# Weight exponentials two blocks apart, output products three ticks later

## The diff under test

An ffn task's first output piece may now stand from tick 17 after its last unit's ticks, where it was 14; in the last batch it stays at 14. And the exponential of a half's query weights stands at least two blocks after that of its key weights, where it was one. `lay_side_work` lays all side work from these numbers, so other pieces, the loads and the stores can take other places as well.

```diff
+OUT_TICKS = (17, 14)
@@ lay_side_work
                 if kind == "ffn" and step == 0 and part == 0:
                     done = max(UNIT_OF[task[1], s, task[2]] for s in range(STAGES))
-                    ready = max(ready, KT * (done + 1) + 14)
+                    ready = max(ready, KT * (done + 1) + OUT_TICKS[task[1] == NB - 1])
@@ weigh_gap
     first = gap_of(end(task, f"dist_{'kq'[side]}{half}")) + 1
     if side:
-        first = max(first, weigh_gap(task, half, 0) + 1)
+        first = max(first, weigh_gap(task, half, 0) + 2)
     return next((gap for gap in range(first, first + WEIGHED_AFTER) if full(gap)), first)
```

## What the kernel has to compute

```
h = layernorm(x); q, k, v = split(h @ qkv_w.T)            # 16 heads of 16
q_weights = exp(q_dists * inv_var)                        # distance to 16 centers per head
k_weights = exp(k_dists * inv_var)
logits = einsum('bihs,bjhs,hs->bijh', q_weights, k_weights, amplitudes)
x = x + softmax(logits / temp) @ v @ out_w.T              # the output product
h = layernorm(x); mix each token with the one before it (mu_r, mu_k)
x = x + sigmoid(xr @ W_r.T) * (relu(xk @ W_k.T)**2 @ W_v.T)
```

## The kernel as it stood

| | |
|---|---|
| time, median of 3 | 2211.49 us (2211.25 to 2212.5) |
| profiled execution, its own time | 2213.16 us |
| its span | 2211.4 us |
| TensorE matmul (PE) busy | 2150.8 us, 97% |
| ScalarE (ACT) busy | 2004.3 us, 91% |
| VectorE (DVE) busy | 899.6 us, 41% |
| GpSimd (POOL) busy | 388.7 us, 18% |
| chain that ended last | PE 75%, ACT 20%, DVE 3%, issue 1%, DMA 1% |
| DMA | 193.03 MB, mean 87 GB/s |
| mean granted TensorE clock | 0.997 |

### One profiled run, no edit

One profiled execution on the slowest core, in us unless ns is written; L12 is line 12 of the kernel. 1 busy time (PEld: TensorE's weight loads), 2 busy tenths in 40 slices (PEclk: granted clock), 3 DMA queues, 4 the chain that ended last, 5 costly groups with the idle time before them and its releaser, 6 DMA issues.

```text
span 2211.4 us, 47575 instructions
## 1 busy us (share of the span) xinstructions
PE 2150.8 (97%) x20452; PEld 910.5 (41%) x20452; DVE 899.6 (41%) x1868; ACT 2004.3 (91%) x2194; POOL 388.7 (18%) x490
## 2 busy tenths in 40 slices
PE   7999999999999999999899999999999999999998
PEld 5434444344444444444344444433333434334445
DVE  5244444534344444444434443321134234213335
ACT  3899999999999999999799999999999999999995
POOL 0334433442111122244202110200000000000001
PEclk9999999999999999999999999999999999999999
DMA  6556435453232233445306222312103130211111
GB/s 178 151 132 159 132 108 135 133 146 97 81 92 85 61 118 85 116 120 130 118 20 152 85 64 78 68 58 59 37 23 78 47 73 27 56 33 37 42 39 39
DMA packets 176455, 193.03 MB, mean 87 GB/s; under 512 B 88640, under 2 KB 108480, under 8 KB 176224
## 3 DMA queue, kind: packets, MB, share of 16 engines
q1 hardware_dynamic: 166960, 174.96, 28.9%
q0 software_dynamic: 7168, 14.69, 2.9%
q10 hardware_dynamic: 2096, 0.14, 0.1%
HBM read 99.03 MB, written 75.94 MB: 79 GB/s over the span
## 4 chain that ended last, share of the span: by engine, by line
PE 75%; ACT 20%; DVE 3%; issue 1%; DMA 1%; SPq 0%; POOL 0%; DVEq 0%; POOLq 0%
PE ps_pv L809 33%; PE ps_scores L790 22%; ACT probs L1126 20%; PE ps_step L837 16%; PE ps_step L854 2%; PE ps_scores L822 1%; PE ps_scores L827 1%; DMA x_ffn<-x 0%; DMA attn<-attn_kept 0%; PE ps_step L816 0%; PE ps_scores L832 0%; PE ps_scores L831 0%; DVE first_stats L1370 0%; DVE prep_stats L1336 0%; DVE prep_a L1290 0%
## 5 line engine op out<-in xcount | busy, mean ns | idle before, releaser
L1126 ACT ACTIVATE probs<-ps_scores 128x1024 f32<-128x1024 f32 x2048 | 1928.5, 1048 | 142.6 <-PE ps_scores L790 138.8
L809 PE MATMUL ps_pv<-probs,vals 128*32 128x512 f32 (+1 forms) x8832 | 1068.8, 574 | 4.3 <-DVE o_raw L1498 2.2
L790 PE MATMUL ps_scores<-q_aug,k_aug 49*128 49x512 f32 x4096 | 723.3, 441 | 30.2 <-ACT probs L1126 17.1
L790 PEld LDWEIGHTS ps_scores<-q_aug,k_aug 49*128 49x128 f32 x4096 | 334.2, 185 | 680.2 <-ACT probs L1126 640.4
L809 PEld LDWEIGHTS ps_pv<-probs,vals 128*32 128x32 f32 x8832 | 304.9, 141 | 287.3 <-issue 180.6
L1261 POOL TENSOR_TENSOR packed<-qk 32x512 f32<-32x512 f32 x224 | 236.1, 1054 | 16.9
L1256 POOL DMA_DIRECT2D packed<-qk x224 | 112.6, 508 | 718.0 <-DVE qk L1431 684.7
L1637 DVE RECIPROCAL den_all<-den_all 128x128 f32<-128x128 f32 x252 | 223.4, 923 | 0.9
L1266 POOL TENSOR_TENSOR k_act<-k_act 128x512 f32<-128x512 f32 x28 | 29.7, 1062 | 1019.2 <-DVE k_act L1434 1019.2
L1498 DVE COPY o_raw<-ps_pv 128x512 f32<-128x512 f32 x64 | 44.3, 692 | 394.0 <-PE ps_pv L809 394.0
L837 PE MATMUL ps_step<-h_t,wqkv 128*32 128x256 f32 x1600 | 106.0, 382 | 0.0
(11 more groups left out here) (212 smaller groups left out, 1027.7 us busy)
## 6 DMA issues: line engine op xcount, KB each, us to landing
k_aug<-k_parts SPq DMA_DIRECT2D x128, 192.0 KB, 4.3
q_aug<-q_parts SPq DMA_DIRECT2D x128, 192.0 KB
k_parts<-parts SPq DMA_DIRECT2D x32, 512.0 KB, 3.5
q_parts<-parts SPq DMA_DIRECT2D x32, 512.0 KB, 3.7
packed<-qk POOLq DMA_DIRECT2D x224, 64.0 KB, 2.9
x_ffn<-x SPq DMA_DIRECT2D x18, 512.0 KB, 4.1
k_parts<-parts SPq DMA_DIRECT2D x32, 256.0 KB, 4.2
q_parts<-parts SPq DMA_DIRECT2D x32, 256.0 KB, 4.5
```

Of the source, the lines that this page charges most:

```text
L790: mm = pe.matmul(ps_scores[:, g % RING, e, :], k_aug[rows, s % 2, pair, kt * P:(kt + 1) * P], q_aug[rows, u % 2, pair, :], start=True, sto ...
L809: mm = pe.matmul(ps_pv[32 * c:32 * c + 32, at], vals[:, s % 2, kt, :, c], probs[:, tick % PROB_SLOTS, c, at], start=(kt == 0), stop=(kt == ...
L1126: act.activation(probs[:, tick % PROB_SLOTS, 2 * pair:2 * pair + 2, :], ps_scores[:, g % RING, :, :], ACT.Exp).then_inc(probs_ready, 1)
```

## Measured

New time over old: 0.9958, so close to no change.

| | before | after |
|---|---|---|
| time, median of 6 | 2211.65 us (2211.16 to 2212.5) | 2202.35 us (2201.83 to 2203.1) |
| ratio, 95% interval | | 0.9958 (0.9945 to 0.997) |
| profiled execution, its own time | 2213.16 us | 2203.10 us |
| its span | 2211.4 us | 2201.1 us |
| PE busy, ACT busy | 2150.8, 2004.3 us | 2149.0, 2003.5 us |

A forecast was written before the change was run, and what follows sets the result against it. TensorE and ScalarE were taken to run in lockstep without slack where the change acts. From 2211.5 us, 5 for the stall and 1.5 for the spacing of weight exponentials came off: 2205 us, range 2199 to 2213.

The forecast's parts named there:

- The stall as the main term: Second batch's first output product: products wait 5.85 us for the load of attn, ScalarE sits idle 7.42 us.
- Removing all of it is worth about 7.1 us: Wait for attn at 1066.67 to 1072.12: ScalarE's idle time over a plain block's, about 7.1 us if all goes.
- So I count on 5 us: Gain counted at that wait: 5 us, since the load also moves three ticks back, perhaps behind the query loads.
- The three ticks, 6.2 us more for the load: Outside the last batch, output products become eligible three ticks later, at 2.06 us a tick: 6.2 us.
- Of two neighbours the second finds no room: Weight exponentials in neighbouring ScalarE blocks: 0.61 us each, room 0.33; spacing returns about 0.3 us per pair, 1.5 us taken.
- The strongest way to the other side: Attn or query load behind K and V loads: fresh 6 to 8 us stall, about 2216 us; slower by over 0.2%: 0.15.

## Afterwards

### Why the prediction was right, and where its sizes were off

The prediction said 2205 us, range 2199 to 2213, faster as the likeliest: it came to 2202.35 us. That the middle was only 2.7 us off is in part luck: it put the stall 3 us too low and the spacing of the weight exponentials 1.5 us too high, and these errors work against each other.

**The stall as the main term: right.** It said that the second batch's first output product stalls on the load of attn and that the change takes this away. The main cause of the measured gain is that stall: TensorE waited 5.85 us there, and the wait is gone. With that load and the load of x beside it alone moved ahead in SyncE's order, and the work of the other engines as before, the wait was gone too. The two blocks of the stall (a block is three exponentials on ScalarE) fell from 14.64 to 6.66 us, 8.0 us, and the kernel from 2212.3 to 2206.9 us only, as a later load had become late. With the store of the statistics also moved ahead and the stores of the values put behind, the kernel took 2205.95 us, and 2204.5 us in the execution that was profiled, against 2212.0 us.

**"Removing all of it is worth about 7.1 us": a little low.** ScalarE's idle time was counted (7.42 less 0.33), and not the late block behind it. After the wait the granted clock was 0.51 for five microseconds, 1.2 GHz, and the matmuls of that stretch took 5.82 us where the same ones took 3.61 us later: 2.2 us on top of the wait. TensorE had been idle for most of the six microseconds before that. The Trainium skill, "TensorE: Matmul & The Clock Gate", Part 1, names these two states, half clock after idling and full clock after work; by that rule a long wait costs more than itself, and the trace agrees, 8.0 us for a wait of 5.85.

**"So I count on 5 us": the term that was mis-sized.** The stall was worth 8.0 us and went as a whole. The prediction let the load fall behind the query loads, because it moved three ticks back in SyncE's order. It left at 1050.97 instead of 1066.67, 11.8 us earlier against the unit that follows, ahead of all of them. A place in the order is not a time: the load stands five ticks, some 10.3 us, ahead of its products there, and it left 17.6 us ahead, as SyncE runs ahead of the ticks until a wait holds it. What held it before was the store of the finished unit, which waited for VectorE to take four reciprocals and scale the unit. In the new layout the layernorm statistics and the split of weights no longer stand between the reciprocals, the scaling begins 16.1 us after the unit's sums are copied out and not 21.5, and no other store stands between it and the load. The Trainium skill, "DMA: Bandwidth & Descriptors", Anatomy of one DMA — SWDGE (gpsimd) path, says that a wait for a semaphore happens on the issuing sequencer and not in the DMA engines; by that rule one store that waits holds every transfer behind it, and the trace agrees: before, SyncE issues nothing from 1032.5 to 1057.22 us, then fourteen transfers one behind the other in 9.3 us, and the load of attn is the fifteenth. With only the statistics moved back on VectorE, and their store with them, the kernel took 2207.7 us, with the wait down to 2.2 us: that order was a part of it, and the stores ahead of the load the rest.

**The three ticks, 6.2 us more for the load: right, and a third of what it got.** In the kernel before, TensorE was free for the products at 1066.27 us, where its wait began, 1.5 us after the start of the unit of the stall; in the kernel after, it takes them 7.7 us after that unit's start, 6.2 us later. The load left 0.4 us too late for even a start and now leaves 17.6 us ahead: 18.0 us, of which 6.2 are the products' and 11.8 the load's own. The load took 5.45 us from issue to the first product, so by these numbers either share would have been about enough; no run parts them. With the products' ticks alone in the change, and all side work laid out from them, the kernel took 2203.0 us, the same ratio, 0.9958, as the whole change.

**"Of two neighbours the second finds no room", 1.5 us: wrong.** The term was for two weight exponentials of ScalarE in neighbouring blocks. With only these put two blocks apart the kernel took 2212.06 us against 2212.32, ratio 0.9998 (0.9988 to 1.0008). In the kernel before, the block with the second weight exponential was late, 3.34 us (321.26 to 324.60), but the next was 3.05 us (324.60 to 327.65) where 3.18 is usual. The short block stands in the rows that the prediction read; it took the 3.45 us from one weight exponential to the next for a loss and did not count what the block behind gives back.

**The strongest way to the other side, a fresh stall elsewhere:** it did not come. TensorE waits for no load of attn or of queries in the kernel after. Side work moved later, so one stretch is 3.44 us shorter and another 3.45 us longer.

With the load, the store of the statistics and the stores of the values moved, the median was 3.3 us short of the whole gain, and the profiled execution 1.4 us short in the unit of the stall. How much of that belongs to the new layout and how much to single executions was not settled.

### What to carry to other kernels

When one wait of several microseconds stands on a saturated engine, look up when the transfer was issued, then what the issuing engine did before, then what that waited for: here the load, SyncE's queue, the store, the scaling on VectorE, the statistics. Count a wait on TensorE with the slow matmuls after it, and read any block that is late together with the next one. A load that leaves only just in time is worth moving by itself, but the transfers that it passes have deadlines too.

### What was not expected of the hardware

- Four value stores took SyncE 3.19 us to issue before, 4.50 us in the kernel that issues the loads of x and attn ahead of the queued stores, and 2.09 us in the one that also puts the value stores behind the query loads, where they left at 1068.70 us; four stores of the unit took 1.70 us. The time to issue a transfer is not a constant. The share of the DMA engines does not explain it alone: it was 1.04 for the 3.19 us (window of 1060 to 1066 us), 0.95 and 0.84 for the 4.50 us (1060 to 1066 and 1066 to 1072 us) and 0.92 for the 2.09 us (1068 to 1071 us).
- A wait of 2.23 us (the kernel with the statistics later on VectorE) was followed by a window, 1070 to 1073 us, at a granted clock of 0.52 (in the four microseconds before it TensorE was busy for 1.87 us):

```profile
1070.00:1073.00 3.00, 3.00 (x26) 1.34 (x28) 0.40 (x1) 2.57 (x3) 0.00 (x0) 0.52 0.75 221
```
